# Unread matmuls on the identity at three places of TensorE's program, in a perceiver block with a mixture of experts

**Profile.** One profiled execution on the slowest core, in us unless ns is written; L12 is line 12 of the kernel. 1 busy time (PEld: TensorE's weight loads), 2 busy tenths in 40 slices (PEclk: granted clock), 3 DMA queues, 4 the chain that ended last, 5 costly groups with the idle time before them and its releaser, 6 DMA issues. The chain is left out here.

```text
span 577.8 us, 11121 instructions
## 1 busy us (share of the span) xinstructions
PE 540.6 (94%) x4017; PEld 432.9 (75%) x4018; DVE 270.1 (47%) x577; ACT 168.0 (29%) x326; POOL 56.0 (10%) x63
## 2 busy tenths in 40 slices
PE   9597999999999768999689999999999999999997
PEld 7466877978888657887467777777777777777775
DVE  2645677677667526898644222222222222222234
ACT  0123444344344304444331222222222222221111
POOL 1100000000000002212202700000000000005310
PEclk9689999999999979999999999999999999999999
DMA  9600000000198048000060300111111111102211
GB/s 296 222 19 20 1 20 18 0 18 18 38 383 351 1 186 363 4 1 0 1 274 28 110 19 19 36 36 36 36 36 36 36 36 36 36 19 73 64 45 47
DMA packets 22332, 43.65 MB, mean 76 GB/s; under 512 B 3841, under 2 KB 19009, under 8 KB 21026
## 3 DMA queue, kind: packets, MB, share of 16 engines
q1 hardware_dynamic: 18578, 37.67, 17.8%
q0 software_dynamic: 1536, 4.20, 2.3%
q10 hardware_dynamic: 2192, 1.42, 0.8%
HBM read 34.10 MB, written 9.18 MB: 75 GB/s over the span
## 5 line engine op out<-in xcount | busy, mean ns | idle before, releaser
L1538 PE MATMUL ps<-w_routed,xnT 128*128 x368 | 106.6, 433 | 0.0
L1538 PEld LDWEIGHTS ps<-w_routed,xnT 128*128 128x128 f32 x368 | 68.2, 190 | 22.9
L1538 PE MATMUL ps<-w_shared,xnT 128*128 128x384 f32 (+1 forms) x256 | 74.2, 434 | 0.0
L1102 ACT COPY hidT<-ps 128x384 f32<-128x384 f32 x39 | 18.6, 478 | 186.0 <-PE ps L1157 186.0
L827 DVE COPY hidT<-ps 128x256 f32<-128x256 f32 x39 | 16.5, 424 | 109.0 <-PE ps L1157 109.0
L1157 PE MATMUL ps<-ident,w_routed 128*128 128x128 f32 x400 | 51.5, 275 | 9.3 <-ACT w_routed L954 2.9
L1538 PEld LDWEIGHTS ps<-w_shared,xnT 128*128 128x128 f32 x256 | 47.4, 190 | 16.2
L1157 PEld LDWEIGHTS ps<-ident,w_routed 128*128 128x128 f32 x400 | 44.2, 141 | 16.6 <-DVE w_routed L552 4.8
L1562 PE MATMUL ps<-w_routed,hidT 128*128 x230 | 53.5, 380 | 0.0
L1562 PEld LDWEIGHTS ps<-w_routed,hidT 128*128 128x128 f32 x230 | 42.1, 190 | 4.8
L1562 PE MATMUL ps<-w_shared,hidT 128*128 128x256 f32 x160 | 37.2, 380 | 0.6 <-ACT hidT L1102 0.6
(11 more groups left out here) (161 smaller groups left out, 725.5 us busy)
## 6 DMA issues: line engine op xcount, KB each, us to landing
w_routed<-in_w_routed SPq DMA_DIRECT2D x8, 1920.0 KB, 13.9
w_shared<-in_w_shared SPq DMA_DIRECT2D x1, 3840.0 KB, 12.2
x_slots<-sil SPq DMA_DIRECT2D x16, 184.0 KB, 2.6
xs<-x_slots SPq DMA_DIRECT2D x23, 128.0 KB, 2.0
y_slots<-y_sb SPq DMA_DIRECT2D x23, 128.0 KB, 1.7
w_routed<-in_ctxT SPq DMA_DIRECT2D x16, 128.0 KB, 2.4
w_shared<-in_w_o SPq DMA_DIRECT2D x1, 2048.0 KB, 13.9
x_sb<-in_x ACTq DMA_DIRECT2D x1, 1024.0 KB, 9.9
```

The costliest lines, as they stand in the source:

```text
L1102: act.copy(hidT[:, 0:3, :], ps[:, 4, 0:CA].rearrange("p (c t) -> p c t", t=P)).then_inc(hT_a, 1)
L1538: last = pe.matmul(ps[:, b, 0:hi - lo], xnT[:, k, :], w(k * 2 * I + c + lo, hi - lo), start=k == 0, stop=k == KT - 1)
```

**Starting point.**

- timed runs: 583.41 us median of 3 (581.11 to 583.91)
- profiled execution: 579.65 us, span 577.8 us
- TensorE matmul busy: 540.6 us (94%)
- TensorE weight load busy: 432.9 us (75%), overlaps the matmuls
- VectorE / ScalarE / GpSimd busy: 270.1 / 168.0 / 56.0 us
- mean granted clock of TensorE: 0.982

**Reference program.**

```python
# x (16, 64, 256), ctx (16, 1601, 256), itok (16, 64): key positions 0..127
# cross attention: 16 heads of 128 + 64 rotary, low-rank q (96) and kv (64)
kv_c, q_c = ctx @ W_kvc, layernorm(x) @ W_dq
scores = (q_nope @ k_nope.T + q_rope @ k_rope.T) / sqrt(192)
scores = where((k <= itok) & (k >= itok - 8), scores, -1e30)
x = x + softmax(scores) @ v @ W_o
# self attention: 16 heads of 16
q, k, v = layernorm(x) @ Wq, layernorm(x) @ Wk, layernorm(x) @ Wv
x = x + softmax((q @ k.T) * tril / 64 ** 0.5) @ v @ Wo
# experts: 8 routed (top 2 by sigmoid, weights normed), 2 shared, inner width 640
xt = layernorm(x)
out = sum over e of comb[:, e] * ((silu(xt @ wg[e].T) * (xt @ wu[e].T)) @ wd[e].T)
out = out + sum over j of (silu(xt @ sg[j].T) * (xt @ su[j].T)) @ sd[j].T
x = x + out
```

**Change tried.** A helper issues n matmuls of the 128x128 identity on itself into a PSUM bank that nobody reads. It is called at three places: 14 of them behind the last projection of the cross attention and ahead of the branch, 8 ahead of the wait for the last two tiles' norms, 24 ahead of the first unit's slots. No wait and no other instruction is changed.

```diff
+            def keep_busy(b, n):
+
+                for _ in range(n):
+                    pe.matmul(ps[:, b, 0:P], ident[:], ident[:], start=True, stop=True)
...
                 stage = Stage(pe, "TAIL", "project", i)
                 stage.end(project_work())
 
+            keep_busy(3, 14)
             general(pe, g_tile)
...
             pe.wait_ge(bs_used, NT)
             for g in range(NT // 2):
+                if g == NT // 2 - 1:
+                    keep_busy(6, 8)
                 pe.wait_ge(c_xn3, 2 * g + 2)
                 for i in (2 * g, 2 * g + 1):
...
             hidden_T(n)
             unit_b(n + 1, shared(1))
             pe.wait_ge(y_done, NA - 1)
+            keep_busy(7, 24)
             slots_T(0)
             down(n, shared(0), True, False)
             pe.wait_ge(slots_done, 1)
```

**Effect.** The edit cost 1.9% of the run time.

The changed kernel takes 592.66 us (median of 10 runs, 590.94 to 596.11), against 581.12 us (median of 10) for the kernel before: a ratio of 1.0194, 95% interval 1.0162 to 1.0225, or 11.3 us more. The profiled execution takes 591.88 us.

A forecast was written before the change was run, and what follows sets the result against it. The prediction took TensorE to bound the stage at the first slots. It summed 583.4 + 5.5 (the 24 matmuls there) - 2.8 (clock regained after the cross attention) = 586.1 us, with a range of 582.4 to 588.2 us.

The forecast's parts named there:

- the third filler: At the first slots, where TensorE has no wait: 24 x 0.23 = 5.5 us, all of it landing on the path.
- The first filler: At the cross attention's end, where TensorE idles 3.61 us: 14 x 0.23 = 3.2 us, fitting into the wait.
- up to 1 us of risk: At the cross attention's end: the branch's flag, read behind the 14 matmuls and not in the wait's shadow, costs up to 1 us.
- The clock behind the first filler: After the cross attention: transposes get back 0.3 us, projections 1.74 us (3.79 to 2.05), values 0.8 us, 2.8 us together.
- The second filler: Ahead of the experts: 8 x 0.23 = 1.8 us fits into the 2.44 us wait, bringing nothing where the clock is full.
- strongest way to the faster side: At the experts' start: if the clock falls there in timed runs, the 8 matmuls save another 3 to 4 us, giving 582.5 us.

**Why the prediction was wrong.**

The forecast was 586.1 us from 583.4 us: 5.5 us added by the third filler, 2.8 us given back by the clock. The kernel took 592.66 us against 581.12 us, 11.3 us or 1.94% more. The direction was right, the sum was not. The main cause is twofold. 24 matmuls stand where TensorE had no wait (5.4 us in the trace). And 14 matmuls stand ahead of a branch and pushed its code load out of the shadow of other work, into the time of a heavy load: 4.9 us in the trace, 6.6 us (3.5 to 9.8) in four timed runs of a kernel with this filler alone.

- **The third filler, 24 matmuls at the first slots: right.** The forecast was 5.5 us, all on the path, as TensorE has no wait there. They take 5.52 us in the trace, and what follows moves by 5.36 us. (The forecast's price of one matmul, 0.23 us, is right, though the 2.05 us that it divided by 16 instructions give 0.13 us each and not 0.12.) Without the first filler, with the second and third left in, the kernel took 586.09 us against 581.47 us (ratio 1.0093, 5.4 us); with the second alone it took 580.56 us, 5.5 us less again, though in another series of runs.
- **The first filler, 14 matmuls at the cross attention's end: the step that failed.** It was sized as fitting into a wait of 3.6 us, with up to 1 us of risk because the branch's flag is then read later. Reading the flag is cheap (497 ns in the trace); the branch is not, and it was in no term of the sum. It takes 3.4 us on TensorE's queue in the kernel before, where it began 1 us into the last projection and so was hidden. Behind the filler it began at 211.3 us, half a microsecond after the loads of four experts' weights, which ran beside it: it lasted 6.5 us, and TensorE stood idle for 5.38 us. From the last projection's end to the next transposes this makes 4.9 us more than before, where the forecast had 0 to 1. Moved behind the branch, the same 14 matmuls left the kernel at 582.86 us against 581.47 us (ratio 1.0022, 0.9980 to 1.0064) instead of 588.19 us. Ahead of the branch but with the weights' load held back until after it, the branch took 3.33 us and the kernel 583.68 us.
- **Why the branch takes so long.** In the trace of the kernel before, the only thing that the DMA engines moved during it is one packet of 0.02 MB in the queue of the kind "instruction", and every trace has one there. The Trainium skill's page "Runtime: NRT & Kernel Launch", section "Instruction fetch mechanics", says that a taken branch to code outside the small window already fetched forces a DMA fetch before execution goes on. The traces agree: 3.4 us with the DMA engines at a share of 0.02, 6.5 us at 0.93, 3.33 us at 0.03.
- **The clock behind the first filler: did not come.** 2.8 us were to come back. But an idle time of 5.38 us followed the filler, the granted clock fell in it (0.69) and was 0.50 behind it, and the projections took 3.79 us as before. Where the filler stood behind the branch, or the loads were held back, the projections took 2.05 us, so it was the long branch that took this term away. The 4.9 us not counted and the 2.8 us not returned are 7.7 of the 8.6 us that the forecast difference (2.7 us) was short of the measured one (11.3); the interval of 9.4 to 13.1 us covers the rest.
- **The second filler, 8 matmuls ahead of the experts: called worthless, which it probably is not.** It was judged by one profile in which the clock stayed full after the 2.44 us wait. In timed runs it made the kernel 2.4 us faster alone (580.56 against 582.95 us, ratio 0.9959, 0.9934 to 0.9985). The likely reason is that the clock falls there in a part of the executions: in two of four traces of kernels without this filler the first projections of the experts took 6.1 to 6.3 us, and in all four with it 4.5 us. The forecast named this as its strongest way to the faster side, with 3 to 4 us. In the changed kernel its effect was not measured by itself. If it saves 2.4 us there too, the second and third together should cost about 3 us, while the kernel with just these two was 5.4 us slower (3.5 to 7.3). The gain's own interval is 0.9 to 3.9 us, so its size is not settled.
- **What stays open:** in the changed kernel's trace the last projection, ahead of any filler, took 5.41 us instead of 3.72, 1.7 us of the span, at a granted clock of about 0.57. The same showed in two more profiles. In the three the projection started between 204.03 and 204.14 us; in the five where it started earlier (203.72) or later (204.69 to 207.87) it took 3.72 us, and the waits just ahead of it are the same in all. So these waits alone do not decide it. That the moment at which this thin stretch comes does is a guess from eight traces. The Trainium skill's page "TensorE: Matmul & The Clock Gate", section "What's actually happening", says that the clock gate's window does not start anew with a kernel; no run here shows or refutes that. What the changed kernel loses by this on average was not measured. In its trace the parts add up: 0.3 us already there before the last projection, 1.7 for that projection, 4.9 for the first filler and the branch, 0.1 at the second filler and 5.4 for the third make 12.3 us, the difference of the spans.

**What to carry to other kernels.**

Before filling an engine's wait, look at what its queue does in it: register loads and branches don't count as busy in a profile, and the 3.4 us of this branch stood in no row of waits while the last projection and the wait behind it hid them. Work put ahead of a branch can push it out of that shadow, and here also into a heavy load. Put the filler behind the branch, where here it cost nothing measurable (though it brought nothing measurable either), and put none where the engine has no idle time. Judge a clock filler by many timed runs and their granted clocks, since the traces here show the clock falling at different places from one kernel to the next, and one profile shows only one execution.

**What was not expected of the hardware.**

- One branch on TensorE's queue, over a path that was not used, lasted 3.33 to 3.65 us with quiet DMA engines (six profiles) and 6.5 us beside a load of about 350 GB/s (two profiles), while on ScalarE, GpSimd and SyncE the branch of the same line took 50 ns. One packet of 0.02 MB of instructions arrives within it each time.
- Two kernels that differ by the 14 matmuls (2.05 us against 3.63 us for the projections that they protect) took the same time within the noise, 580.05 and 580.56 us; in their traces the clock kept at the one place was lost at another, just ahead of it (5.41 us against 3.72).
